# A graph network's four layers on one core: strips built in 96 of 128 chunks, and the second layer beside the last 32

## The chip, the cores and the metric

The kernel runs on one core of a Trainium2 chip. The core has a matrix engine (TensorE, PE in the profile; its weight loads are PEld), a vector engine (DVE), an activation engine (ACT), GpSimd (POOL), which issues the gathers here, and SyncE (SP), which issues other DMAs. Sixteen DMA engines serve all queues. The metric is the device time of one execution in microseconds (us).

## The reference

There are 8192 nodes of 32 features and 262144 edges, sorted by destination. Each of four layers computes a message per edge, sums the messages by destination node, adds them to x and normalises each row:

```python
x = _layernorm(x + _L0_gnn_ref(x, L0_gnn_weight, src, dst, edge_type_64), axis=-1)
x = _layernorm(x + _L1_gnn_ref(x, edge_index, edge_weight), axis=-1)
x = _layernorm(x + _L2_gnn_ref(x, edge_index), axis=-1)
x = _layernorm(x + _L3_gnn_ref(x, edge_index, edge_attr_4, edge_attr_32, L3_gnn_W1, ...), axis=-1)
# L0: segment_sum(x[src] @ weight[type], dst)     64 matrices of 32 x 32
# L1: segment_sum(x[src] * edge_weight, dst)
# L2: segment_sum(x[src], dst)
# L3: segment_sum(products of x[src], 4 numbers and an MLP of 32 numbers of the edge, dst) + a linear term
```

Layers 1 and 2 are products with one sparse 8192 x 8192 matrix each: the summed edge weights, and the counts of edges, from source to destination.

## The kernel before, in words

**Setup.** PE multiplies x by all 64 matrices of layer 0 and ACT stores the table in HBM (`rel_table`). DVE and PE find where each destination's edges begin, and POOL fetches each destination's 64 records into `csr`.

**Layer 0 and the strips.** Edges go in 128 chunks of 2048. For each chunk POOL issues 16 gathers of 128 rows (`gather`, L497, the DMA at L506) into one of four slots of `gathered`, once SP has loaded the chunk's indices (L426). PE's `scatter_chunk` (L786, matmul at L767) multiplies the rows by the one-hot of their destinations, and DVE's `add_chunk` (L1220, L1217) adds the sums to `acc` and frees the slot. In the same loop 128 strips of 64 destinations are built for layers 1 and 2. A strip has two halves. For each, DVE's `half_strip` (L1174) makes one-hots (L1182, L1185) and weighted ones (L1188) in one of two buffers, once PE is done with the half before the last, and PE's `strip_half` (L803, L817) makes four groups of products from it. A group gives weights and counts, which ACT's `strip_rows` (L580) copies out of PSUM as four bytes (L591) and as two (L592) and stores to `adj` and `counts` in HBM. For four strips at a time `prepare_slots` (L1146) and `take_slots` (L1162) on DVE, with a turn on PE between them (`turn_slots`, L795, L799), set up the keys. A loop of 32 rounds holds four chunks and four strips each: DVE issues half 0, then the sums of the chunk before and the next one-hot (`chunk_onehot`, L1193), then half 1; PE issues the scatter, half 0 and half 1.

**Layers 1 and 2.** A number on the chip, `dense_ok`, says whether every edge was found in the strips. If so, `normalise(0)` runs, SP's `load_strips` (L449, L461) reads the strips back in loads of 2 MB through six buffers, and PE's `dense_strips` (L855) multiplies x by them: layer 1 in float32, in four column groups of 32 (L884), layer 2 with x in three bfloat16 parts and the counts as float16 (L888). Eight strips at a time are summed over all sources, copied by ACT (L618), turned by PE (L867) and taken by DVE (L1328), and `normalise` follows (L1122 to L1133). If not, both layers gather and scatter as layer 0 does.

**Layer 3** gathers again, beside DVE's and PE's products for the edges. The change leaves it as it is.

Each engine runs its instructions in the order in which the code issues them, and waits on semaphores where the code says so; nothing plans the order but the code. The lines that set the order in a round are these:

```python
half_strip(s, 0, due(-4) if before else None, made(1))      # DVE, L1286
if before:
    add_chunk(0, c - 1, (s - 1) % SLOTS)
chunk_onehot(c, s)
half_strip(s, 1, due(0) if before else None, made(2))

scatter_chunk(0, c - 1, (s - 1) % SLOTS, rows_due)           # PE, L824
strip_half(0, due, ready)
scatter_extra(0, c - 1, (s - 1) % SLOTS)
strip_half(1, due, ready)
```

## Time and profile before

| what | us |
|---|---|
| median of 3 runs (lowest, highest) | 6640.05 (6638.01, 6651.38) |
| the profiled execution's own time | 6645.18 |
| its span | 6643.4 |
| setup, to the first half of a strip | 279.0 |
| layer 0 and strips, to the end of the last scatter | 2916.5 |
| layer 1, first load to last load landed | 2923.0 to 3625.2 |
| layer 2, products | 3654.8 to 3983 |
| layer 3, from the store of its rows | 4000.8 to the end |

Over the span PE is busy 78%, DVE 64%, POOL 60% and ACT 44%. Busy shares are means over stages with different limits, so each stage is read by itself. In the tables `x` is a count of instructions; PEclk is the granted clock of TensorE as a share of full speed; the DMA share is that of the core's 16 DMA engines.

### The profile page before, as it was taken

The numbers are of one execution on the slowest core, as the hardware profiler recorded it, in microseconds if no ns is written. First come the engines' busy times: TensorE is split into PE (matmuls) and PEld (weight loads), VectorE is DVE, ScalarE is ACT, GpSimd is POOL, SyncE is SP. The second block draws the span as 40 slices with busy tenths as digits, with TensorE's granted clock in tenths as the row PEclk, the third lists the DMA queues.
The fourth block names the chain that finished last, engine by engine and source line by source line (L and its number), as shares of the span: only waits on it lengthen the run. The fifth ranks groups of instructions, "written<-read, shape, count | busy, mean of one in ns | idle before, by whom it ended". The sixth has DMA issues, their size and how long they took to land.

```text
span 6643.4 us, 124961 instructions
## 1 busy us (share of the span) xinstructions
PE 5149.1 (78%) x43024; PEld 3994.4 (60%) x43025; DVE 4238.3 (64%) x7842; ACT 2910.6 (44%) x7150; POOL 4007.9 (60%) x4168
## 2 busy tenths in 40 slices
PE   6777776677777666765555777999999999999997
PEld 3366776667666666641111435777777777777776
DVE  4366666666666666630001006999999999999998
ACT  4444343344344333420000005666666666666665
POOL 0677777777777777730000006777777777777774
PEclk7555555555555555566676996888888888888887
DMA  9644444444444444469999991111111111111111
GB/s 273 264 172 167 166 167 166 167 167 179 159 181 167 167 166 166 169 253 387 387 387 386 376 366 35 28 28 29 28 28 28 30 28 28 30 28 28 28 30 21
DMA packets 512177, 1005.50 MB, mean 151 GB/s; under 512 B 180257, under 2 KB 247906, under 8 KB 478306
## 3 DMA queue, kind: packets, MB, share of 16 engines
q1 hardware_dynamic: 289890, 453.14, 19.7%
q10 hardware_dynamic: 88800, 475.02, 18.1%
q0 software_dynamic: 133120, 71.57, 5.9%
q8 instruction: 338, 5.54, 0.3%
q14 instruction: 29, 0.24, 0.0%
HBM read 521.51 MB, written 476.05 MB: 150 GB/s over the span
## 4 chain that ended last, share of the span: by engine, by line
POOL 58%; issue 20%; DMA 15%; PE 5%; DVE 1%; ACT 1%; POOLq 0%; SPq 0%; DVEq 0%; ACTq 0%
POOL gathered L506 58%; DMA arena<-adj 10%; DMA arena<-counts 4%; PE psum L710 1%; PE psum L884 1%; PE psum L888 1%; PE psum L767 1%; DMA rel_table<-arena 1%; ACT table_out L542 0%; DMA rel_table<-table_out 0%; PE psum L736 0%; DMA arena<-in_L_gnn_weight 0%; ACT arena L542 0%; PE psum L949 0%; DMA arena<-arena 0%
## 5 line engine op out<-in xcount | busy, mean ns | idle before, releaser
L506 POOL DMA_INDIRECT gathered<-x_rows,idx x2048 | 1941.9, 948 | 1730.9 <-issue 1730.9
L506 POOL DMA_INDIRECT gathered<-rel_table,idx x2048 | 2000.7, 977 | 633.0 <-issue 633.0
L591 ACT COPY arena<-psum 128x512 f32<-128x512 f32 x1024 | 604.3, 590 | 1587.5 <-PE psum L817 1533.8
L949 PE MATMUL psum<-w,arena 65*128 65x256 f32 x4096 | 1198.3, 445 | 2.2 <-DVE arena L1392 2.2
L949 PEld LDWEIGHTS psum<-w,arena 65*128 65x128 f32 x4096 | 889.8, 225 | 267.8 <-issue 139.7
L817 PE MATMUL psum<-arena 64*128 64x64 bf16 (+1 forms) x12288 | 535.8, 254 | 535.7 <-DVE arena L1188 496.1
L767 PE MATMUL psum<-gathered,arena 128*128 128x32 f32 x4096 | 795.8, 371 | 188.7 <-DMA gathered<-rel_table,idx 187.1
L767 PEld LDWEIGHTS psum<-gathered,arena 128*128 128x128 f32 x4096 | 783.3, 298 | 205.2 <-issue 191.3
L767 PE MATMUL psum<-arena 128*128 128x184 f32 x4096 | 889.4, 377 | 7.7 <-DVE acc L1217 7.7
L767 PEld LDWEIGHTS psum<-arena 128*128 128x128 f32 x4096 | 856.2, 236 | 44.6 <-issue 8.3
L817 PEld LDWEIGHTS psum<-arena 64*128 64x128 bf16 x12288 | 493.6, 119 | 577.6 <-issue 561.4
L669 ACT ACTIVATE arena<-gathered,sh 128x32 f32<-128x32 f32 x2048 | 448.1, 307 | 535.2 <-DMA gathered<-x_rows,idx 535.2
L1392 DVE TENSOR_TENSOR arena<-psum,arena 128x256 f32<-128x256 f32 x1536 | 670.7, 492 | 0.0
L1328 DVE COPY acc<-psum 128x128 f32<-128x128 f32 x32 | 9.3, 292 | 1014.8 <-PE psum L867 1014.8
L884 PE MATMUL psum<-arena,xn 128*32 128x512 f32 x2048 | 386.8, 896 | 297.6 <-DMA arena<-adj 282.0
L592 ACT CAST arena<-psum 128x512 f16<-128x512 f32 x1024 | 613.0, 599 | 0.0
L570 ACT ACTIVATE arena<-iota,key_all 128x128 f32<-128x128 f32 x2048 | 610.5, 387 | 3.1 <-DVEq L1269 3.1
L1217 DVE SCALAR_TENSOR_TENSOR acc<-psum,in_first,acc 128x32 f32 x128 | 32.1, 251 | 843.1 <-PE psum L767 843.1
L817 PE MATMUL psum<-table_out 64*128 64x64 bf16 (+1 forms) x12288 | 530.2, 255 | 47.8 <-ACT arena L592 35.5
L940 PE MATMUL psum<-arena,w 32*65 32x512 f32 x1024 | 400.7, 696 | 179.2 <-ACT arena L660 99.7
L817 PEld LDWEIGHTS psum<-table_out 64*128 64x128 bf16 x12288 | 488.6, 120 | 76.2 <-issue 58.9
L1406 DVE TENSOR_REDUCE arena<-arena 128x384 f32<-128x768 f32 x512 | 490.4, 958 | 0.0
(173 smaller groups left out, 5395.6 us busy)
## 6 DMA issues: line engine op xcount, KB each, us to landing
adj<-arena ACTq DMA_DIRECT2D x128, 2048.0 KB
arena<-adj SPq DMA_DIRECT2D x128, 2048.0 KB, 19.9
counts<-arena ACTq DMA_DIRECT2D x128, 1024.0 KB
arena<-counts SPq DMA_DIRECT2D x64, 2048.0 KB, 19.9
rel_table<-table_out ACTq DMA_DIRECT2D x16, 2048.0 KB, 7.4
rel_table<-arena ACTq DMA_DIRECT2D x16, 2048.0 KB
gathered<-rel_table,idx POOLq DMA_INDIRECT x2048
arena<-in_edge_attr SPq DMA_DIRECT2D x128, 256.0 KB
```

Source lines behind the costliest of these rows:

```text
L506: pool.indirect_dma_start(gathered[:, s, j, :], None, rows[l], bass.IndirectOffsetOnAxis(ap=idx[:, s, j:j + 1], axis=0),).then_inc(rows_in ...
L570: a = act.activation(onehot[:, s % 2, j, :], iota1[:, :], ACT.Square, scale=-1.0, bias=key_all[:, bass.ds(c * TILES + j, 1)])
L591: act.copy(w_to, made[:, 0]).then_inc(w_out, 1)
L592: act.copy(c_to, made[:, 1]).then_inc(c_out, 1)
L669: a = act.activation(z[:, s % 2, j, MUL:], gathered[:, s, j, :], ACT.Copy, scale=sh[:, s, j, 0:1])
L767: mm = pe.matmul(bank_s[:, 0:message.shape[-1]], onehot[:, s % 2, j, :], message, start=(j == 0), stop=(j == TILES - 1))
L817: mm = pe.matmul(psum[:, 2 * r + a, 2 * HIS * i:2 * HIS * i + both.shape[2]], oh_lo[h][rows_of, u, :], both[rows_of, g, :, j], start=(i == ...
L884: mm = pe.matmul(psum[F * g:F * g + F, banks + n % 2, :].rearrange("p (s d) -> p s d", d=STRIP_D), xn[:, hi, :], by_hi[:, k, :, :], start= ...
L940: pe.matmul(bank_h[q % 2][0:HID + 1, :], w1[F * q:F * q + F, :], edge_T[F * q:F * q + F, :], start=True, stop=True, tile_position=(F * q, ...
L949: mm = pe.matmul(pair[g % 2][:, WN * q:WN * q + WN], hidden[:, s % 2, q, P * g:P * g + P], w2[:, :], start=True, stop=True)
L1392: last = dve.tensor_tensor(prod_v[:, :, m], split(w[:, :, Q_END:WN], MUL), over_o(zs[:, tiles, ZC + m:5 * MUL:3], MUL), ALU.mult)
L1406: dve.tensor_reduce(split(to[:, :, MQ:MSG], 4), half.rearrange("p j n (k i) -> p j n i k", k=2), AX.X, ALU.add).then_inc(half_v, 1)
```

## The change

- The 128 strips are built beside the first 96 chunks: a round has three chunks and four strips, so that a scatter comes ahead of halves 0, 3 and 6 of eight. Three slots of rows are used in turn there, and one buffer for the one-hot. The last 32 chunks come after the strips are stored.
- While these 32 chunks run, layer 1 is multiplied source by source. Nodes are normalised in eight parts of 1024 as their chunks are done (`normalise_part`, on DVE and ACT). SP loads the weights of 8 strips by 8 blocks of sources per load through seven buffers; PE takes a set of two loads (32 matmuls of 256 columns, in four column groups) between scatters, 1.75 sets per chunk on average and the last ten after the last chunk. The sums of all strips stay in four banks of PSUM. ACT issues the index loads in this stretch.
- The counts are one byte: ACT casts them to an 8-bit float, they are stored as bytes, and PE reads them as 8-bit floats. A load of 2 MB holds twice as many, and the matmuls stay 1024 of 512 columns. DVE checks per pair of blocks that a source does not repeat too often within four places (`repeats`), with four compares and a reduce more in `prepare_slots`; `dense_ok` also requires this, and that the late chunks reach no node of a part that is normalised before them.
- The sums of layers 1 and 2 are added to x from PSUM, and x is no longer stored to HBM after layers 0 and 1.

The diff, cut to its core:

```diff
@@ -22,13 +22,20 @@
 GROUPS = 8
 SUPER = 8
 LOADS = 6
+TRIO = 3
+LATE = 32
+WIDE = 16
+LOADS_1 = 7
+COUNT_HI = 32
+REPEATS = 4
...
+        def load_slot(n):
+
+            return (n + 2) % LOADS
+
...
+        def sets_by(i):
+
+            return 7 * i // 4
 
...
+            def early_indices(c, s, due):
+
+                sp.wait_ge(slot_freed, due)
+                sp.dma_start(idx[:, s, :], key_i[:, bass.ds(c * TILES, TILES)]).then_inc(idx_in[s], 16)
+
...
-            stage(0)
+            with looped(sp, 0, ROUNDS) as it:
+                for s in range(TRIO):
+                    early_indices(it * TRIO + s, s, it * TRIO + (s + 2))
+            for s in range(TRIO):
+                early_indices(EARLY + s, s, EARLY + s + 2)
...
+            def load_weights(n):
+
+                part_hi, first = n // CHUNKS_IN, SUPER * (n % CHUNKS_IN)
+                if n >= LOADS_1:
+                    sp.wait_ge(strip_used[0], (n - LOADS_1) // 2 + 1)
+                sp.dma_start(load_1[n % LOADS_1].rearrange("p (s k) -> p s k", s=SUPER),
+                             adj[first:first + SUPER, :, SUPER * part_hi:SUPER * part_hi + SUPER, :]
+                             .rearrange("s p h d -> p s (h d)")).then_inc(strip_in[0][n % LOADS_1], 16)
+
+            def load_counts(n):
+
+                parts = HIS // COUNT_HI
+                first, part_hi = SUPER * (n // parts), COUNT_HI * (n % parts)
+                sp.wait_ge(*((strip_used[1], n - LOADS + 1) if n >= LOADS else (strip_used[0], load_after(n))))
+                k = load_slot(n)
+                sp.dma_start(load_in[k].bitcast(U8).rearrange("p (s k) -> p s k", s=SUPER),
+                             counts[first:first + SUPER, :, part_hi:part_hi + COUNT_HI, :]
+                             .rearrange("s p h d -> p s (h d)")).then_inc(strip_in[1][k], 16)
+
...
+
+            with looped(pool, 0, ROUNDS):
+                for s in range(TRIO):
+                    gather_chunk(0, s)
+            with looped(pool, 0, LATE // SLOTS):
+                for s in range(SLOTS):
+                    gather_chunk(0, s)
...
                     act.wait_ge(strip_made, due(n + 1))
                     act.copy(w_to, made[:, 0]).then_inc(w_out, 1)
-                    act.copy(c_to, made[:, 1]).then_inc(c_out, 1)
+                    act.copy(c_to, made[:, 1], saturate=False).then_inc(c_out, 1)
...
+            def late_indices(c, s, due):
+
+                act.wait_ge(slot_freed, due)
+                act.dma_start(idx[:, s, :], key_i[:, bass.ds(c * TILES, TILES)]).then_inc(idx_in[s], 16)
+
...
+            def wide_sums():
+
+                act.wait_ge(strip_used[0], SETS)
+                for m in range(4):
+                    for q in range(2):
+                        a = act.copy(wide_sum[:, m, :].rearrange("p (q a s d) -> p q a s d", q=2, a=2, s=SLOTS)[:, q],
+                                     psum[:, m, :].rearrange("p (q s a d) -> p q a s d", q=2, a=2, s=SLOTS)[:, q])
+                    a.then_inc(strip_out[0], 1)
+
...
+                for n in range(2):
+                    normalise_part(n)
+                with looped(act, 0, 5) as it:
+                    late_round(it)
+                    normalise_part(it + 2)
+                with looped(act, 5, LATE // SLOTS - 1) as it:
+                    late_round(it)
+                late_indices(CHUNKS - 1, SLOTS - 1, CHUNKS + 1)
+                normalise_part(7)
+                wide_sums()
+                normalise(1, store=False)
+                strip_sums()
+                normalise(2)
             with act.Else():
...
+            def strip_round(due, ready, chunk, rows_due, slots_due, first=False):
+
+                for h in range(2 * SLOTS):
+                    if h % TRIO == 0:
+                        s = (h // TRIO - 1) % TRIO
+                        known = not (first and h == 0)
+                        if known:
+                            scatter_chunk(0, chunk(h // TRIO - 1), s, rows_due(h // TRIO - 1))
+                    strip_half(h % 2, lambda n: due(GROUPS * (h // 2) + n), lambda n: ready(4 * (h // 2) + n))
+                    if h % TRIO == 0 and known:
+                        scatter_extra(0, chunk(h // TRIO - 1), s)
+                    if h == TRIO:
+                        turn_slots(slots_due)
+
+            strip_round(lambda n: n, lambda n: n, lambda k: k, lambda k: 16 * TILES,
+                        SLOT_LINKS * 2 + TAKE_LINKS, first=True)
             with looped(pe, 1, ROUNDS) as it:
-                for s in range(SLOTS):
-                    strip_chunk(it * SLOTS + s, s, lambda n: it * (GROUPS * SLOTS) + (GROUPS * s + n),
-                                lambda n: it * 16 + (4 * s + n), it * (16 * TILES) + 16 * TILES * (s > 0))
-                    if s == 1:
-                        turn_slots(it * (SLOT_LINKS + TAKE_LINKS) + (SLOT_LINKS * 2 + TAKE_LINKS))
...
+            def weight_set(i):
+
+                part_hi, m = i // SUPER, i % SUPER
+                if m == 0:
+                    pe.wait_ge(part_ready, part_hi + 2)
+                by_hi = []
+                for n in (2 * i, 2 * i + 1):
+                    pe.wait_ge(strip_in[0][n % LOADS_1], 16 * (n // LOADS_1 + 1))
+                    by_hi.append(load_1[n % LOADS_1].rearrange("p (s h d) -> p h s d", s=SUPER, d=STRIP_D))
+                for k in range(SUPER):
+                    for g in range(4):
+                        mm = pe.matmul(
+                            psum[F * g:F * g + F, m // 2, 4 * STRIP_D * (m % 2):4 * STRIP_D * (m % 2 + 1)]
+                            .rearrange("p (s d) -> p s d", d=STRIP_D),
+                            xn[:, SUPER * part_hi + k, :], by_hi[g // 2][:, k, 4 * (g % 2):4 * (g % 2) + 4, :],
+                            start=(part_hi == 0 and k == 0 and m % 2 == 0), stop=(part_hi == SUPER - 1 and k == SUPER - 1),
+                            tile_position=(0, F * g), skip_group_check=True)
+                mm.then_inc(strip_used[0], 1)
...
+            def turn_sums():
+
+                pe.wait_ge(strip_out[0], 4)
+                for m in range(SUPER):
+                    for a in range(2):
+                        for g in range(4):
+                            at = F * (2 * m + a)
+                            mm = pe.matmul(psum[:, g, at:at + F],
+                                           wide_sum[F * g:F * g + F, m // 2, 2 * P * (m % 2) + P * a:2 * P * (m % 2) + P * a + P],
+                                           stack[F * g:F * g + F, :], start=True, stop=True, tile_position=(F * g, 0))
+                mm.then_inc(strip_turned[0], 1)
...
+                        pe.wait_ge(strip_in[1][load_slot(load)], 16 * (load // LOADS + 1))
+                        by_hi = load_in[load_slot(load)].bitcast(F8).rearrange("p (s h d) -> p h s d", s=SUPER, d=STRIP_D)
+                        for k in range(COUNT_HI):
+                            hi = COUNT_HI * m + k
+                            mm = pe.matmul(psum[0:lanes, 2 + n % 2, :].rearrange("p (s d) -> p s d", d=STRIP_D),
+                                           x_parts[:, hi, :, :].rearrange("p k f -> p (k f)"), by_hi[:, k, :, :],
+                                           start=(hi == 0), stop=(hi == HIS - 1))
+                        mm.then_inc(strip_used[1], 1)
                         if m == 0 and n > 0:
...
+                    scatter_extra(0, EARLY + i, i % SLOTS)
+                    for n in range(sets_by(i), sets_by(i + 1) if i + 1 < LATE else SETS):
+                        weight_set(n)
+                turn_sums()
+                pe.wait_ge(parts_ready, 1)
+                count_strips()
             with pe.Else():
+                with looped(pe, 0, LATE // SLOTS) as it:
+                    for s in range(SLOTS):
+                        scatter_chunk(0, it * SLOTS + (EARLY + s), s, late_rows(s, it))
+                        scatter_extra(0, it * SLOTS + (EARLY + s), s)
...
+            def normalise_part(part_of):
+
+                blocks = bass.ds(part_of * SUPER, SUPER)
+                mean = st1[:, 0:SUPER].unsqueeze(2).to_broadcast([P, SUPER, F])
+                scale = st3[:, 0:SUPER].unsqueeze(2).to_broadcast([P, SUPER, F])
+                dve.wait_ge(part_ready, part_of + 1)
+                dve.tensor_tensor(cen_part, xn[:, blocks, :], acc[:, blocks, :], ALU.add).then_inc(part_steps, 1)
+                dve.wait_ge(part_steps, part_of * 4 + 1)
+                dve.tensor_reduce(st1[:, 0:SUPER], cen_part, AX.X, ALU.add).then_inc(part_steps, 1)
+                dve.wait_ge(part_steps, part_of * 4 + 2)
+                dve.tensor_scalar(st1[:, 0:SUPER], st1[:, 0:SUPER], 1.0 / F, None, ALU.mult).then_inc(part_steps, 1)
+                dve.wait_ge(part_steps, part_of * 4 + 3)
+                dve.tensor_tensor(cen_part, cen_part, mean, ALU.subtract).then_inc(part_sq, 1)
...
                 slots_made(dve.tensor_copy(slot_f[:, 2], bits.bitcast(F32)), due(8))
+
+                slots_made(dve.tensor_scalar(slot_i[:, 0], words, NODES - 1, None, ALU.bitwise_and), due(9))
+                for k in range(1, REPEATS + 1):
+                    same = dve.tensor_tensor(slot_same[:, k - 1, :, 0:SLOT - k], slot_i[:, 0, :, 0:SLOT - k],
+                                             slot_i[:, 0, :, k:SLOT], ALU.is_equal)
+                slots_made(same, due(10))
+                slots_made(dve.tensor_reduce(repeats[:, bass.ds(q, 1)],
+                                             slot_same.rearrange("p k b s -> p (k b s)"), AX.X, ALU.add), due(11))
 
             def take_slots(turn, due):
...
+            def strip_round(due, made, chunk, next_slots, first=False):
+
+                for h in range(2 * SLOTS):
+                    half_strip(h // 2, h % 2, None if first and h < 2 else due(GROUPS // 2 * h - GROUPS // 2), made(h + 1))
+                    if h % TRIO == 0:
+                        s = h // TRIO
+                        if not (first and h == 0):
+                            add_chunk(0, chunk(s - 1), (s - 1) % TRIO)
+                        chunk_onehot(chunk(s), s)
+                    if h == TRIO:
+                        next_slots()
 
...
-                strip_chunk(s, s, lambda n: GROUPS * s + n, lambda n: 2 * s + n, before=s > 0)
-                if s == 1:
-                    prepare_slots(1, lambda n: SLOT_LINKS + TAKE_LINKS + n)
+            strip_round(lambda n: n, lambda n: n, lambda k: k,
...
+                            lambda: prepare_slots(it + 1, slot_due))
+                take_slots(it + 2, lambda n: slot_due(SLOT_LINKS + n))
+            add_chunk(0, EARLY - 1, TRIO - 1)
+            dve.wait_ge(added[0], EARLY + 1)
+            chunk_onehot(EARLY, 0)
+            dve.wait_ge(strip_made, GROUPS * CHUNKS)
+            dve.tensor_reduce(found_col[:, 0:1], found[:, 0:ROUNDS], AX.X, ALU.add)
+            dve.tensor_reduce(found_col[:, 1:2], repeats[:, 0:ROUNDS], AX.X, ALU.max).then_inc(found_ready, 1)
+            dve.wait_ge(found_turned, 2)
+            link(dve.tensor_reduce(found_row[:, 0:1], bank_slot[0:1, 0:P], AX.X, ALU.add))
+            link(dve.tensor_reduce(found_row[:, 1:2], bank_slot[0:1, P:2 * P], AX.X, ALU.max))
+            link(dve.tensor_scalar(found_row[:, 2:3], found_row[:, 0:1], float(EDGES), None, ALU.is_equal))
+            link(dve.tensor_scalar(found_row[:, 3:4], found_row[:, 1:2], float(REPEATS), None, ALU.is_le))
+            link(dve.tensor_tensor(found_row[:, 2:3], found_row[:, 2:3], late_min[0:1, 3, 0:1], ALU.mult))
+            dve.tensor_tensor(dense_ok[:, :], found_row[:, 2:3], found_row[:, 3:4], ALU.mult).then_inc(dense_known, 1)
...
+            def late_chunk(c, s, following=True):
+
+                add_chunk(0, c, s)
+                if following:
+                    chunk_onehot(c + 1, s + 1)
...
             with dve.If(dense):
...
+                dve.wait_ge(x_loaded, 16)
+                for n in range(2):
+                    normalise_part(n)
+                with looped(dve, 0, 5) as it:
+                    late_round(it)
+                    normalise_part(it + 2)
+                with looped(dve, 5, LATE // SLOTS - 1) as it:
+                    late_round(it)
+                last_round()
+                normalise_part(7)
+                dve.sem_inc(sq_done, 2)
```

## Rows read from the trace of the kernel before

**Rows 1.** Busy us per stretch: length, PE, PEld, DVE, ACT, POOL, PEclk, DMA share, GB/s.
```profile
280.00:2917.00 2637.00, 1867.43 (x28768) 1777.57 (x28768) 1685.14 (x2144) 1051.97 (x2048) 2000.33 (x2048) 0.56 0.46 167
2924.00:3628.00 704.00, 408.82 (x2168) 91.30 (x2168) 16.50 (x23) 13.24 (x33) 0.00 (x0) 0.70 1.05 387
3655.00:3983.00 328.00, 246.86 (x1144) 138.49 (x1142) 4.37 (x15) 9.60 (x30) 0.00 (x0) 0.99 1.03 375
```

**Rows 2.** Costliest groups: line, engine, operation, count, busy us, mean ns, idle before.
```profile
L506 POOL DMA_INDIRECT gathered<-rel_table,idx x2048 | 2000.7, 977 | 633.0 <-issue 633.0
...
L767 PE MATMUL psum<-gathered,arena 128*128 128x32 f32 x4096 | 795.8, 371 | 188.7 <-DMA gathered<-rel_table,idx 187.1
...
L592 ACT CAST arena<-psum 128x512 f16<-128x512 f32 x1024 | 613.0, 599 | 0.0
```

**Rows 3.** Who waited for whom, 280 to 2917 us: us in total, times, longest.
```profile
PE psum L767 <- DMA gathered<-rel_table,idx: 187.1, 50, 10.3
```

**Rows 4.** Timeline of a chunk: start, length, engine, line, [idle before, releaser].
```profile
1628.83 0.35 DVE L1151 TENSOR_SCALAR slot_i<-arena 128x128 int32 x1
...
1631.89 2.29 DVE L1182 TENSOR_TENSOR table_out<-psum,slot_T 128x2048 bf16<-128x2048 f32 x1
...
1633.54 0.90 PE L799 MATMUL psum<-ident,slot_f 128*128 128x128 f32 x3
...
1634.46 7.01 PE L767 MATMUL psum<-gathered,arena 128*128 128x32 f32 x32
...
1644.71 2.28 DVE L1182 TENSOR_TENSOR arena<-psum,slot_T 128x2048 bf16<-128x2048 f32 x1
...
1649.43 2.28 DVE L1182 TENSOR_TENSOR table_out<-psum,slot_T 128x2048 bf16<-128x2048 f32 x1
1649.76 2.05 PE L817 MATMUL psum<-arena 64*128 64x128 bf16 x48 [3.91 <-DVE arena L1188]
...
1652.12 2.09 PE L817 MATMUL psum<-arena 64*128 64x128 bf16 x48 [0.31 <-ACT arena L592]
```

**Rows 5.** Busy time during three scatters, columns as in rows 1.
```profile
1655.60:1662.50 6.90, 6.90 (x33) 6.83 (x34) 0.00 (x0) 0.00 (x0) 5.38 (x6) 0.50 0.99 404
1738.00:1745.00 7.00, 6.99 (x34) 6.93 (x36) 0.00 (x0) 0.00 (x0) 5.48 (x6) 0.50 0.97 387
1758.10:1762.60 4.50, 4.49 (x34) 4.44 (x36) 2.53 (x5) 0.91 (x2) 3.58 (x4) 0.80 0.74 302
```

**Rows 6.** Groups of instructions by line, later stages: a reduce, and a turn.
```profile
L1401 DVE TENSOR_REDUCE arena<-arena 128x256 f32<-128x512 f32 x512 | 348.4, 680 | 0.0
...
L919 PE MATMUL psum<-w_self,group_xT 32*128 32x32 f32 x128 | 10.4, 406 | 6.8 <-ACT group_xT L648 6.8
```

**Rows 7.** Timeline where stages meet, columns as in rows 4.
```profile
279.04 2.29 DVE L1182 TENSOR_TENSOR table_out<-psum,slot_T 128x2048 bf16<-128x2048 f32 x1
...
2909.43 7.04 PE L767 MATMUL psum<-gathered,arena 128*128 128x32 f32 x32
...
2922.97 55.88 SPq L461 DMA_DIRECT2D arena<-adj  x12
...
3625.16 3.26 PE L884 MATMUL psum<-arena,xn 128*32 128x512 f32 x16 [3.50 <-DMA arena<-adj]
3628.50 0.65 ACT L618 COPY arena<-psum 128x256 f32<-128x256 f32 x2 [43.82 <-PE psum L884]
...
3654.75 19.37 PE L888 MATMUL psum<-arena,table_out 128*96 128x512 f16 x80 [24.48 <-DVE table_out L1349]
...
3674.77 13.99 PE L888 MATMUL psum<-arena,table_out 128*96 128x512 f16 x64
...
3689.41 7.09 PE L888 MATMUL psum<-arena,table_out 128*96 128x512 f16 x32
...
4000.78 0.37 ACTq L563 DMA_DIRECT2D x_rows<-xn  x1
```

**Rows 8.** DMA queue of the gathers: packets, MB, share of 16 engines.
```profile
q0 software_dynamic: 133120, 71.57, 5.9%
```

More of the change, by code:

```diff
@@ L554, in _, with normalise @@
                     table_store(g, k)
-            def normalise(l):
+            def normalise(l, store=True):
                 act.wait_ge(sq_done, 2 * l + 1)
@@ L1333, in _, with take_strips @@
+            def take_strips():
+                for n in range(CHUNKS // SUPER):
+                    dve.wait_ge(strip_turned[1], n + 1)
+                    blocks = xn[:, 4 * n:4 * n + 4, :].rearrange("p b f -> p (b f)")
+                    dve.tensor_tensor(blocks, blocks, psum[:, 6 + n % 2, 0:P], ALU.add).then_inc(strip_added[1], 1)
+                dve.wait_ge(strip_added[1], CHUNKS // SUPER)
+                dve.sem_inc(slot_freed, 2 * CHUNKS)
+            LINKS = 14
             dve.wait_ge(dense_known, 1)
@@ L1334, in _ @@
             dense = is_dense(dve)
+            before = chain[0]
             with dve.If(dense):
-                take_strips(1)
-            with dve.Else():
-                dve.wait_ge(weight_in, 16)
-                scatter_layer(1)
-            normalise(1)
-            dense = is_dense(dve)
-            with dve.If(dense):
+                dve.wait_ge(x_loaded, 16)
+                for n in range(2):
[8 more added lines that the diff above has]
+                dve.sem_inc(sq_done, 2)
+                dve.sem_inc(std_done, 2)
+                dve.sem_inc(x_ready, 1)
+                dve.wait_ge(strip_turned[0], 1)
+                normalise(1, by_gathers=False)
@@ L1349, in _ @@
                 dve.tensor_copy(x_parts[:, :, 2, :], rest).then_inc(parts_ready, 1)
-                take_strips(2)
-            with dve.Else():
+                take_strips()
+                normalise(2, by_gathers=False)
+                assert chain[0] <= before + LINKS, chain[0] - before
+                dve.sem_inc(setup, before + LINKS - chain[0])
+            chain[0] = before
+            with dve.Else():
+                with looped(dve, 0, LATE // SLOTS - 1) as it:
+                    late_round(it)
+                last_round()
+                normalise(0)
+                dve.wait_ge(weight_in, 16)
+                scatter_layer(1)
+                normalise(1)
                 scatter_layer(2)
-                dve.sem_inc(setup, 4)
-            normalise(2)
+                normalise(2)
+                assert chain[0] == before + LINKS, chain[0] - before
             link(dve.memset(acc[:, BLOCKS:, :], 0.0))
```

289 lines of the change are left out of this document (137 added, 152 removed).

## The prediction

> **What bounds the kernel now.** Read first the table of stages [rows 1]. Three stretches are touched by the change. From 280 to 2917 us the 128 chunks of layer 0 and the 128 strips run, with a DMA share of only 0.46 and POOL busy 2000 of 2637 us. From 2924 to 3628 the strips come back for layer 1, with a DMA share of 1.05 at 387 GB/s: DMA is the bound. From 3655 to 3983 the counts come back for layer 2, again at 1.03. Second, the costliest groups [rows 2]: one gather DMA holds POOL for 977 ns and leaves 633.0/2048 = 309 ns before the next, so 1.286 us; a chunk has 16, so 20.4 to 20.6 us, and 128 of them fill the 2637 us. POOL sets the first stage. Third, who waited for whom [rows 3]: PE waited for gathered rows 50 times, 187.1 us in all, only 1.46 us per chunk. So just under POOL's pace lies a second bound, and it decides this case.
>
> That second bound is the ping-pong of DVE and PE [rows 4]. PE scatters a chunk (1634.46, 7.01 us). DVE adds it and makes the next one-hot, and starts on half a strip at 1644.71, which is 3.24 us after the scatter's end. The next half follows 4.72 us later (1649.43). PE starts a half 5.05 us after DVE did (1644.71 to 1649.76) and needs 4.45 us for it (to 1652.12 + 2.09). The wait of 3.91 us in front of it, released by DVE, is the sign. With S for the scatter, a chunk with one strip costs S + 3.24 + 5.05 + 4.45 = S + 12.74. A round of four adds one turn of 0.92 us [rows 4]. S is 7.0 us where the granted clock is 0.50 (1.2 GHz) and 4.5 where it is 0.80 (a mix with 2.4 GHz) [rows 5]; the mean is 795.8/128 = 6.22 [rows 2]. The round is then 4 x 6.22 + 51.0 + 0.9 = 76.8 us. Measured: 2637/32 = 82.4 less 187.1/32 = 5.8 of waits for rows, 76.6. The chain is understood.
>
> **The change part by part: the first stage.** Now a round has four strips, three chunks and the slot work, and POOL needs only 3 x 20.4 = 61.1 us for it. The chain per round, in the order in which the new code issues it (halves 0 to 7, scatters ahead of halves 0, 3 and 6):
> - From the scatter at half 0 to that at half 3: S + 3.24, two halves of DVE in turn (4.72 + 5.05, the first hidden on PE by the second), 4.45 on PE: S + 17.5. The scatter covers DVE's half 0, and half 3 later.
> - From half 3 to half 6: the same, and the slot work in the middle, before PE's turn. The old eight steps took 3.06 us (1628.83 to 1631.89) [rows 4]. New are a mask and four compares of 128 elements, each bounded by 0.35 us as the first row of [rows 4], and a reduce of 512, 0.68 [rows 6]: 2.4 us (at least nothing, if they fell into waits; PE stands idle behind them, so they don't). S + 22.9.
> - From half 6 to the next half 0: S + 12.7. The second slot part (some 2 us) lies beside the scatter.
>
> Sum 3 S + 53.1. As POOL is no longer late, no scatter waits for rows; if the 50 that waited were slow (7.0), the other 78 average (795.8 - 350)/78 = 5.7. That gives 70.2 us per round, 9 more than POOL needs: **the bound passes from POOL to the DVE and PE chain**, and a third of the gain of leaving 32 chunks out of this stage is given back. PE alone would need 8 x 4.45 + 3 x 5.7 + 0.9 = 54 us, so it is the alternation, not the busy share, that bounds. ACT's copies (four pairs per half) stay behind PE if the cast to one byte costs what that to two does, 599 ns [rows 2]; I take this, with no gain below it and twice as the upper bound, which adds about 8 us to a round. The smaller stores (2.5 MB for 3 MB) are hidden either way, since the DMA share is 0.46.
>
> The first half starts at 279.04 [rows 7] and 2.4 later with the new steps, 281. 32 rounds of 70.2 are 2246: the scatter of chunk 95 starts at 2528 and ends at 2534. In the kernel before, the last scatter ends at 2916.5 and the first load issues at 2922.97 [rows 7], 6.5 later. The one-hot ahead, a second reduce and turn and three more links add about 4 (an estimate from the 0.35 us of [rows 4] and DVE's 2.2 us one-hot): first load at 2544.
>
> **The late stage.** 128 loads took from 2922.97 to 3625.16, 702 us [rows 7]. Beside them are now 32 chunks, of which three are already gathered. Their DMA time: queue q0 took 5.9% of 16 engines over 6643 us for 4160 DMAs [rows 8], 94 ns each of all sixteen, so 512 DMAs add 48 us. At 3.5 loads of 5.4 us a chunk (19 us) plus 1.5 for the gather, a chunk gets 20.5 us from DMA and 20.4 from POOL. PE needs 5.7 to 7.0 for the scatter and 1.75 sets of two loads at 3.26 us or so each [rows 7], 11.4: it fits, and the ring of seven buffers covers one scatter. DVE's normalise parts and ACT's eight small steps fall into waits, as DVE is busy only 16.5 of 704 us there [rows 1]. The idx loads, now on ACT's queue, are ahead by three chunks. So 750 us and the last set's 6.5: 3301. Below: 702, if the gathers find gaps. Above: 60 us more, if the 256-column matmuls of a set can't hide their weight loads and PE with scatter passes DMA's pace.
>
> **Between the layers.** Before: 3628.4 to 3654.75, 26.3 us [rows 7]. Three more pairs of copies (0.65 a pair [rows 7]) and a turn of 128 instructions instead of 8, at 10.4 us by a row of the same form [rows 6]: 37.6. Counts start at 3338.
>
> **The counts.** Half the bytes, 26 loads not yet in flight at 5.4 us: 141 us. But the matmuls stay 1024 of 512 columns. With data waiting, 64 took from 3674.77 to 3689.41 with the turn between [rows 7], 14.64, so 16 strips need 234 and with a slower start 236 us: PE takes over from DMA, and 328 us become 236, not half. The granted clock there is 0.99 [rows 1], 2.4 GHz. No row shows a one-byte operand; the bounds are half the time (then DMA decides, 75 us better) and twice (220 worse), and I take that of the two-byte row. The Trainium skill, "TensorE: Matmul & The Clock Gate", section "Weight-path perf modes", says that fp8 outside its double mode runs at the speed of bf16; by it the stage is PE-bound as above, and halved bytes can't halve it.
>
> Counts end at 3574. From 3983 to the rows' store at 4000.78 [rows 1, 7] one add of 2.3 goes: 15.3, so 3590. Behind it nothing changes. Against 4000.8 that is 411 us less: span 6643.4 - 411 = 6232, and the profiled execution's 6645.2 becomes 6234; the median shown is 5 lower. I round the small unknowns up and say **6240 us**.
>
> **The rivals.**
> - *POOL or a faster chain keeps the first stage.* If all scatters run at 4.5 us the round is 66.6, 115 us better: 6125. If DVE and PE overlap more than I read, the round is 61.1 and the time 6240 - 32 x 9.1 = 5950. For it: busy sums stay under 61 us. Against: the 3.91 us wait stands in front of nearly every second half. 10% for the first, 6% for the second.
> - *One-byte operands cost.* ACT's cast at twice: +8 us x 32 = 270, 6510. A one-byte matmul at half speed: 6460. Late PE overrun: 6300. Against: 512-element copies to four bytes and to two cost the same within 2%. Together 17%, most of it between 6320 and 6500.
> - *The slower side: gathers starve under full DMA.* In the late stage POOL's 29 remaining chunks share rings with seven loads of 2 MB. If a chunk took g us, the stage is 29 g + 90 (three chunks ahead, ten sets behind). It passes the kernel before from g = (750 + 400 - 90)/29 = 37 us, 1.8 times the pace now; at twice, 40.8, the time is 6240 + 29 x 40.8 + 90 - 750 = 6760. For it: no row has gathers beside loads. Against: with a DMA share of 0.99 at 404 GB/s, under stores, POOL was busy 5.38 of 6.90 us [rows 5], its usual 76 to 78%. 5%. The Trainium skill, "DMA: Bandwidth & Descriptors", section "Queues, rings and completion order", says each DMA engine goes round-robin over its queues packet by packet, so a gather waits for a packet and not for a 2 MB load; by it this rival falls.
> - *The test on the chip fails* (a late chunk reaching back, or repeats over four). Then layers 1 and 2 gather: 256 chunks of 20.4 us in place of some 1000, over 10000 us. The edges are sorted and random: 1%.
>
> **How the numbers follow.** Forecast 61%, its own band 6180 to 6330; faster rivals 16%; costlier bytes and late PE 17%; slower 6%. Range 6090 to 6470: it leaves out the POOL-paced case, the full ACT cost and the slower side, some 15 to 20%. About 0.2% (13 us) is what a measurement can tell from no change; faster 0.93, same 0.01, slower 0.06.
>
> **What would show it.** POOL idle between chunks until about 2530, PE's waits there released by DVE and none by gathered rows, rounds of 67 to 74 us; a DMA share near 1.05 for some 750 us with POOL busy beside it; then PE over 95% busy for some 236 us with the DMA share falling to zero before its end. Wrong if POOL is gapless in the first stage, if a chunk in the late stage is far over 21 us, if ACT's cast is over 0.7 us, or if 512 columns of counts take over 0.23 us.

## The result, and the profile after

| | us |
|---|---|
| before, median of 8 runs (lowest, highest) | 6646.7 (6638.0, 6653.7) |
| after, median of 8 runs (lowest, highest) | 6292.7 (6278.3, 6301.6) |
| after / before, 95% interval | 0.9467 [0.9456, 0.9479] |
| span of the profiled execution after | 6305.8 |

The change makes the kernel 354 us faster. The forecast was 6240, so 53 us too low. Its sum gave 6229 for the median, and 11 us were added for unnamed small terms, so the sum itself is 64 too low. The execution in the profile took 6307.6, some 15 us more than the median; the steps below are read from it.

The stages, columns as in [rows 1]: the early stage (strips and 96 chunks), the late one (32 chunks beside layer 1), its steady middle, and the counts.

```profile
281.00:2607.00 2326.00, 1689.38 (x27744) 1594.97 (x27744) 1655.01 (x2238) 1051.88 (x2048) 1548.03 (x1559) 0.57 0.43 157
2611.00:3372.00 761.00, 484.02 (x5056) 313.12 (x5056) 104.89 (x157) 7.02 (x17) 456.70 (x484) 0.74 1.05 367
2700.00:3200.00 500.00, 328.69 (x3456) 215.00 (x3456) 74.59 (x100) 2.87 (x8) 360.44 (x383) 0.75 1.06 365
3408.00:3645.00 237.00, 236.47 (x1144) 140.36 (x1144) 4.66 (x16) 9.70 (x31) 0.00 (x0) 0.99 0.65 231
```

In the early stage no column comes near its length: POOL fell from 76% to 67% of it, and no other engine took its place. The late stage is full of DMA; the counts are full of PE, with the DMA share down from 1.03 to 0.65.

The costliest groups, which answer to [rows 2], and the queue of the gathers [rows 8], from the page after:

```profile
q0 software_dynamic: 133120, 71.57, 6.1%
...
L558 POOL DMA_INDIRECT gathered<-rel_table,idx x2048 | 2010.9, 982 | 962.2 <-issue 638.5
...
L866 PE MATMUL psum<-gathered,arena 128*128 128x32 f32 x4096 | 734.8, 352 | 10.5 <-issue 4.0
...
L664 ACT CAST arena<-psum 128x512 fp8e4<-128x512 f32 x1024 | 611.3, 597 | 0.0
```

A gather costs POOL what it did, the cast to one byte takes 597 ns where that to two took 599, and POOL's idle time rose from 633.0 to 962.2 us. Who waited for whom from 281 to 2607 us, as in [rows 3]:

```profile
POOL gathered L558 <- DMA idx<-key_i: 296.5, 52, 9.8
PE psum L916 <- DVE arena L1356: 248.8, 65, 4.2
PE psum L916 <- DVE table_out L1356: 142.4, 34, 7.1
PE psum L916 <- ACT arena L664: 124.1, 313, 3.0
...
PE psum L898 <- DVE repeats L1327: 115.8, 32, 3.9
...
PE psum L866 <- DMA gathered<-rel_table,idx: 3.6, 1, 3.6
```

POOL is early now: it waits for indices, which are loaded when a slot is free. PE waited 187.1 us for gathered rows before and 3.6 after. What it waits for is DVE, 391.2 us for halves and 115.8 for the slot work. One round on the timeline, columns as in [rows 4]:

```profile
1609.36 7.03 PE L866 MATMUL psum<-gathered,arena 128*128 128x32 f32 x32
...
1619.63 0.21 DVE L1311 TENSOR_SCALAR slot_i<-arena 128x128 int32 x1
...
1622.55 0.88 DVE L1324 TENSOR_TENSOR arena<-slot_i 128x126 f32<-128x126 int32 x4
...
1624.29 0.90 PE L898 MATMUL psum<-ident,slot_f 128*128 128x128 f32 x3 [3.52 <-DVE repeats L1327]
1624.36 2.29 DVE L1350 TENSOR_TENSOR table_out<-psum,slot_T 128x2048 bf16<-128x2048 f32 x1
...
1629.42 2.05 PE L916 MATMUL psum<-table_out 64*128 64x128 bf16 x48 [4.22 <-DVE table_out L1356]
...
1638.52 6.42 PE L866 MATMUL psum<-gathered,arena 128*128 128x32 f32 x32
```

The slot work takes 1619.63 to 1624.36, 4.73 us; PE stands behind it and, 4.22 us more, behind DVE's next half. The points where stages meet, as in [rows 7]:

```profile
2599.76 7.04 PE L866 MATMUL psum<-gathered,arena 128*128 128x32 f32 x32
...
2612.80 22.84 SPq L500 DMA_DIRECT2D arena<-adj  x6
...
3372.54 5.64 PE L968 MATMUL psum<-arena,xn 128*32 128x256 f32 x64 [5.36 <-DMA arena<-adj]
...
3378.24 2.31 ACT L696 COPY arena<-psum 128x256 f32<-128x256 f32 x8 [102.20 <-PE psum L968]
...
3408.38 1.94 PE L1012 MATMUL psum<-arena,table_out 128*96 128x512 fp8e4 x4 [23.27 <-DVE table_out L1547]
...
3659.57 0.41 ACTq L627 DMA_DIRECT2D x_rows<-xn  x1
```

| step | forecast | measured |
|---|---|---|
| a round of the early stage | 70.2 | 72.4 |
| first load of the late stage | 2544 | 2612.8 |
| first load to the end of the last set | 757 | 765.4 |
| from there to the counts | 37.6 | 30.2 |
| the counts | 236 | 236.5 |
| store of layer 3's rows | 3590 | 3659.6 |

Up to the store of layer 3's rows the whole miss lies ahead of the first load, 69 us; what comes between the two cancels to 1. Layer 3 then took 2646.2 us, against 2642.6 before.

### The profile page after: what moved, and what is told of

It reads as the page before. It is cut to its first block, busy times and chain, and to the rows that moved or that the text cites. A ratio compares the mean times of both kernels' runs of the same rounds, so it can differ in the third digit from the quotient of the medians.

```text
span 6305.8 us, 129305 instructions
## 1 busy us (share of the span) xinstructions
PE 5061.8 (80%) x45073; PEld 4043.3 (64%) x45074; DVE 4296.9 (68%) x8085; ACT 2905.7 (46%) x7140; POOL 4018.4 (64%) x4168
## 4 chain that ended last, share of the span: by engine, by line
POOL 30%; PE 23%; issue 19%; DMA 13%; DVE 9%; ACT 4%; ACTq 1%; DVEq 1%; POOLq 0%; SPq 0%
POOL gathered L558 30%; PE psum L866 10%; DMA arena<-adj 10%; PE psum L916 6%; PE psum L1012 4%; DVE arena L1350 2%; ACT arena L664 2%; DVE arena L1356 1%; PE psum L809 1%; DMA table_out<-adj 1%; PE psum L968 1%; DMA rel_table<-arena 1%; DVE table_out L1356 1%; ACT arena L663 1%; DVE arena L1353 1%
## 5 line engine op out<-in xcount | busy, mean ns | idle before, releaser
L558 POOL DMA_INDIRECT gathered<-rel_table,idx x2048 | 2010.9, 982 | 962.2 <-issue 638.5
L916 PE MATMUL psum<-arena 64*128 64x64 bf16 (+1 forms) x12288 | 530.9, 254 | 296.2 <-DVE arena L1356 248.8
L866 PE MATMUL psum<-gathered,arena 128*128 128x32 f32 x4096 | 734.8, 352 | 10.5 <-issue 4.0
L866 PEld LDWEIGHTS psum<-gathered,arena 128*128 128x128 f32 x4096 | 719.2, 276 | 35.0 <-issue 24.5
L916 PE MATMUL psum<-table_out 64*128 64x64 bf16 (+1 forms) x12288 | 530.9, 254 | 220.7 <-DVE table_out L1356 142.4
L916 PEld LDWEIGHTS psum<-arena 64*128 64x128 bf16 x12288 | 490.9, 119 | 332.4 <-issue 321.4
L916 PEld LDWEIGHTS psum<-table_out 64*128 64x128 bf16 x12288 | 490.4, 119 | 262.5 <-issue 199.6
L664 ACT CAST arena<-psum 128x512 fp8e4<-128x512 f32 x1024 | 611.3, 597 | 0.0
L968 PE MATMUL psum<-arena,xn 128*32 128x256 f32 x3520 | 366.5, 534 | 251.3 <-DMA arena<-adj 197.1
L1069 PE MATMUL psum<-arena,w 32*65 32x512 f32 x1024 | 419.5, 739 | 158.1 <-ACT arena L759 99.9
L759 ACT ACTIVATE arena<-psum,bias 65x512 f32<-65x512 f32 x512 | 324.0, 678 | 339.4 <-PE psum L1069 339.2
```

The source lines that it names most:

```text
L558: pool.indirect_dma_start(gathered[:, s, j, :], None, rows[l], bass.IndirectOffsetOnAxis(ap=idx[:, s, j:j + 1], axis=0),).then_inc(rows_in ...
L664: act.copy(c_to, made[:, 1], saturate=False).then_inc(c_out, 1)
L866: mm = pe.matmul(bank_s[:, 0:message.shape[-1]], onehot_of(l, s)[:, j, :], message, start=(j == 0), stop=(j == TILES - 1))
L916: mm = pe.matmul(psum[:, 2 * r + a, 2 * HIS * i:2 * HIS * i + both.shape[2]], oh_lo[h][rows_of, u, :], both[rows_of, g, :, j], start=(i == ...
L968: mm = pe.matmul(psum[F * g:F * g + F, m // 2, 4 * STRIP_D * (m % 2):4 * STRIP_D * (m % 2 + 1)] .rearrange("p (s d) -> p s d", d=STRIP_D), ...
L1069: pe.matmul(bank_h[q % 2][0:HID + 1, :], w1[F * q:F * q + F, :], edge_T[F * q:F * q + F, :], start=True, stop=True, tile_position=(F * q, ...
```

## The experiments

Each compares with the changed kernel (6292.7) unless said otherwise. "Round" is the time from the first to the last start of a strip's products (L916), over 32; S is the busy time of the first stage's scatters over their number. An "issue" wait is one for which the profile shows no cause. Dots stand for lines of code or of a profile that are not shown.

**1. Does the order of DVE and PE bound the early stage?** DVE makes halves h and h + 1 ahead of the sums and the one-hot:

```diff
-                    half_strip(h // 2, h % 2, ...)
+                    if h % TRIO != 1:
+                        half_strip(h // 2, h % 2, ...)
                     if h % TRIO == 0:
-                        s = h // TRIO
+                        s, n = h // TRIO, h + 1
+                        half_strip(n // 2, n % 2, ...)
```

> Changed kernel, but DVE makes both halves that follow a scatter before it takes the scattered sums (halves 0 and 1, 3 and 4, 6 and 7). Theory A (the first stage is bound by the alternation of DVE and PE, 53.3 us plus three scatters, 72.4 us per round): with both halves ready PE runs scatter, half and half without a gap; by the same durations the chain falls to about 60 us, under POOL's 61.1, so POOL is the bound again and 32 x 11 = 350 us go: about 5940. Rival B (PE's own queue bounds: halves, scatters, turn and ACT's copies): no change, 6290. Rival C (the ring of three slots and its index loads bound, as POOL is seen waiting for indices): no change, 6290.

Measured: 6082.4 [0.9148, 0.9179 of before], 210 less; the direction of the first theory, 60% of its size. PE's waits from 281 to 2370 us, and its scatters:

```profile
PE psum L916 <- ACT arena L664: 122.4, 336, 1.5
PE psum L898 <- DVE repeats L1327: 119.5, 32, 4.0
...
PE psum L866 <- issue: 50.6, 32, 2.3
...
PE psum L916 <- ACT arena L663: 41.7, 51, 1.0
...
PE psum L916 <- DVE table_out L1356: 9.5, 2, 7.1
```

```profile
L866 PE MATMUL psum<-gathered,arena 128*128 128x32 f32 x3072 | 643.6, 389 | 53.5 <-issue 50.6 <-DMA gathered<-rel_table,idx 2.8
```

The waits for DVE's halves are gone, 391.2 to 9.8 us, so the alternation was the bound. Of these 381 us, 34 went to slower scatters (609.7 to 643.6), 40 to waits for ACT and 59 to PE's own issue; the last strip products start 238 us earlier. PE, busy 1725 of 2089 us and waiting 361 behind ACT, the slot work and its issue, is now the bound; halving POOL's work in this order (2) changes nothing in the round.

**2. Does POOL bound it?** Half of the gathers of layer 0, in the changed kernel, in the kernel before, and in the order of 1:

```diff
-                for j in range(TILES):
+                for j in range(TILES // 2 if l == 0 else TILES):
...
```

> Changed kernel with 8 of 16 gathers per chunk in layer 0 (the other half of the rows is left out; the scatter's matmuls stay). Theory A: POOL does not bound the first stage any more, so its rounds stay at 72.4 us within 1; in the late stage the DMA engines lose half of the gathers' 48 us, so 20 to 45 us less: 6250 to 6275. Rival (POOL or the ring still paces the first stage): rounds well under 70 us, 6100 or less.

> The kernel before with 8 of 16 gathers per chunk in layer 0 (the other half of the rows is left out). Theory A: POOL's 81.5 us per round of four chunks hid an alternation of 4 x 6.2 + 51.9 = 76.7 us; with POOL out of the way the round falls only to that, or to 77.5 if the scatters keep the mean of 6.35 us seen in the changed kernel: 32 x 4 to 5.5 us, 130 to 175 us less, about 6470 to 6515. Rival (PE's busy 58 us per round is the next bound): 32 x 23 us, some 740 less, 5900.

> The kernel with two halves ahead, and with 8 of 16 gathers per chunk in layer 0 (half of the rows left out). Theory: with two halves ahead POOL bounds the first stage at 61 to 62 us per round with the chain close under it at about 60; without POOL the round falls by 1 to 3 us, 30 to 100 less in the first stage, and 20 to 45 in the late stage. Rival (POOL far above the chain): 54 us per round or less, 220 less and more.

Measured: 6252.8 (40 less), 6395.3 (one run; 245 less than before) and 6045.3 (one run; 37 less than 1). In the changed kernel the round fell only from 72.4 to 71.6, no more than between executions of the same early stage (72.1 and 71.6 in the runs with half of the counts' products and of the weight loads, 6 and 7). In the order of 1 it went from 64.9 to 65.1. The late stage, from its first load to its last set, fell by 27 and 25 us. So POOL doesn't bound the first stage of either. In the kernel before it did, and what came next there is the chain: the first stage of that run, then its scatters:

```profile
280.00:2667.00 2387.00, 1798.73 (x28768) 1713.54 (x28768) 1680.04 (x2145) 1051.60 (x2048) 1022.27 (x1024) 0.56 0.46 178
```

```profile
L767 PE MATMUL psum<-gathered,arena 128*128 128x32 f32 x4096 | 731.0, 351 | 2.7 <-issue 1.6
```

The expectation, 130 to 175 less, took off little more than the waits for rows. S fell too, from 6.22 to 731.0/128 = 5.71, and by the prediction's form a round is 4 x 5.71 + 51.9 = 74.7 us; the whole stage over 32 is 2387/32 = 74.6. The form holds, and 5.7 is what a scatter cost in that order when no rows were late.

**3. The price of S.** Half of a scatter's products left out:

```diff
-                for j in tiles:
+                for j in (tiles[::2] if l == 0 else tiles):
...
```

> The changed kernel with the even eight of the 16 products of each first-layer scatter (the other half of the sums is left out; every gather stays). Theory of the prediction's chain: a round is 3 S + 53.3 us, with S the scatter (6.35 us as it ran); with half of the products S is about 3.2, the round 62.9, just above POOL's 62.2: 32 x 9.5 = 305 us less, 5985, and no less than 280 off if POOL comes first in some rounds. Rival: the scatters lie beside VectorE's work and not on the chain; the time then hardly moves (over 6200).

Measured: 5998.8 (one run), 294 less. S fell to 296.7/96 = 3.09 and the round to 62.6; 3 x 3.09 + 53.3 is 62.6. POOL meets it there:

```profile
L558 POOL DMA_INDIRECT gathered<-rel_table,idx x1543 | 1545.3, 1001 | 470.2 <-issue 470.2
```

Busy and issue time fill the 2015 us of that stage. The round fell by 9.8 us, which is three times the 3.26 that a scatter lost: a scatter stands on the chain with its full length, three times a round.

**4. ACT's stores.** ACT issues 256 stores in the early stage, and its copies free PE's banks. A strip's two stores on the timeline of the changed kernel:

```profile
1603.12 0.34 ACTq L666 DMA_DIRECT2D adj<-arena  x1
1603.56 2.39 ACTq L668 DMA_DIRECT2D counts<-arena  x1
...
1606.12 0.59 ACT L663 COPY arena<-psum 128x512 f32<-128x512 f32 x1 [2.68 <-issue]
...
1607.34 2.09 PE L916 MATMUL psum<-table_out 64*128 64x128 bf16 x48 [2.65 <-ACT arena L664]
```

SP issues them instead, between its loads of indices, in the changed kernel and in the order of 1:

```diff
-                act.dma_start(adj[bass.ds(c, 1)]..., stage_w[s % 2]).then_inc(w_stored[s % 2], 16)
+                sp.dma_start(adj[bass.ds(c, 1)]..., stage_w[s % 2]).then_inc(w_stored[s % 2], 16)
...
```

> The changed kernel in its own order, with one edit: SyncE issues the 256 stores of the strips instead of ScalarE. Theory: in this order the chain is the alternation of VectorE and PE, and ScalarE has room; of its issues only nine held PE up by more than 0.8 us in the early stage, 24.65 us in all, so at most 25 us go: 6265 to 6290 against 6290. Rival: ScalarE's issues cost here what they cost in the order with two halves ahead (47 us): about 6245.

> The kernel with two halves ahead, and the strips' stores issued by SP in place of ACT. In the changed kernel PE waited 9 times for 2.7 us each behind ACT while it issued stores, 25 us in all. Theory: where POOL bounds the first stage this is slack, so within 15 us of two halves ahead. Rival (ACT's issues are on the chain of the new order, once per strip): 50 to 100 us less.

Measured: 6214.5 [0.9341, 0.9368 of before], 78 less, and 6035.8 [0.9059, 0.9103], 47 less than 1. Both theories failed: the first allowed 25 and the second 15. The scatters in the early stage of the changed kernel, then of its twin with the stores on SP (busy us, mean ns), and the twin's wait for ACT:

```profile
L866 PE MATMUL psum<-gathered,arena 128*128 128x32 f32 x3072 | 609.7, 376 | 8.6 <-issue 4.0 <-DMA gathered<-rel_table,idx 3.6
```

```profile
L878 PE MATMUL psum<-gathered,arena 128*128 128x32 f32 x3072 | 546.8, 351 | 8.6 <-issue 4.5 <-DMA gathered<-rel_table,idx 3.2
```

```profile
PE psum L928 <- ACT arena L680: 93.6, 315, 0.4
```

The waits for ACT fell by 30.5 us, about what the theory gave to them. The rest is S: 62.9 us, from 6.35 to 5.70. Together 93, and the last strip products start 90.6 us earlier. That is 15 us more than between the medians, as the changed kernel's profile is of an execution 15 us above its median: the same early stage, unedited, had an S of 6.26 and 6.16 in the runs with half of the counts' products (6) and of the weight loads (7). S of 5.70 lies clear of these.

What a scatter takes goes with the granted clock. Two of the changed kernel, columns as in [rows 1]:

```profile
1567.90:1572.20 4.30, 4.30 (x37) 4.24 (x36) 0.20 (x1) 1.18 (x3) 1.89 (x2) 0.86 0.62 252
1609.36:1616.39 7.03, 7.03 (x37) 6.97 (x36) 0.00 (x0) 1.18 (x3) 5.27 (x6) 0.50 0.29 90
```

At 0.50 (1.2 GHz) throughout, a scatter takes 7.00 to 7.04 us. In the changed kernel 54 of the 96 ran so, with the stores on SP 30. Why the clock was higher there isn't shown. That the stores are issued on ACT doesn't settle S alone: in the kernel before with half of the gathers ACT issued them too, and S was 5.71; in the order of 1 taking them away moved S only from 6.70 to 6.54.

**5. PE's turn of the slots**, in the order of 1 with the stores on SP, one half later, and the same with half of the gathers:

```diff
-                    if h == TRIO:
+                    if h == TRIO + 1:
                         turn_slots(slots_due)
```

> The order with two halves ahead, stores issued by SyncE, and PE's three turns of the slots one half later in a round (after half 4 instead of half 3). Theory: in that order PE is the bound, at 64.1 us a round, and the wait for VectorE's preparation (109.0 us in 29 rounds, 3.8 us a round) stands in its path; without it PE alone would give 60.3 us, and POOL's 48 gathers, 1.30 us each with their issue (62.2 us a round), bound the round: 1.9 us less in each of 32 rounds, 60 us in all, 5975 against 6036. Rival A: the wait moves with the turn, as VectorE then makes its next halves later and PE waits for those: no change, 6036. Rival B: POOL's 31 us of waits for the indices stay on its chain (1.1 us a round): 63.2 us a round, 30 us less, 6005.

> The kernel with the turn later, with 8 of the 16 gathers of a chunk in the first layer (half of the rows are left out). Theory: POOL was the bound there, so the round now falls to PE's own 60.3 us: 32 x 1.9 = 61 us less than the kernel with the turn later, and some 28 us more in the late stage, as the half gathers gave in the earlier pair of that order: about 90 us less, 5885. Rival: PE or VectorE bound the kernel with the turn later, and only the late stage's 28 us go: 5945 to 6010.

Measured: 6018.2 [0.9045, 0.9073 of before], 18 less than in 4 where 60 were expected, and 5961.6 (one run). The intervals of 4 and of this run overlap, so the 18 are not clear of noise; the round fell from 63.8 to 63.0. POOL's gathers from 281 to 2310 us and two of PE's waits there:

```profile
L574 POOL DMA_INDIRECT gathered<-rel_table,idx x1558 | 1554.6, 998 | 474.7 <-issue 470.8 <-DMA idx<-key_i 4.0
```

```profile
PE psum L928 <- ACT arena L680: 120.1, 341, 1.4
PE psum L928 <- DVE arena L1368: 83.3, 33, 3.5
```

The 116 us behind the slot work are gone, but 83 came back one half later, most of what rival A said, and POOL has no gap left: 1554.6 + 474.7 fills 2029 us. With half of the gathers the round fell only from 63.0 to 62.5, and 27 us went in the late stage. So POOL (62.5 us for 48 gathers) and PE's chain without it (62.5) each lie half a us under the measured round; taking away POOL's work alone gives no more than that. This kernel, all gathers in place, has the lowest median of those that leave nothing out, 4.4% under the changed one.

**6. The counts.** Two-byte counts (64 loads of 2 MB in place of 32), and every second product of the counts left out:

```diff
-F8 = mybir.dt.float8e4
-U8 = mybir.dt.uint8
+F8 = mybir.dt.float16
+U8 = mybir.dt.float16
...
```

```diff
-                        for k in range(COUNT_HI):
+                        for k in range(0, COUNT_HI, 2):
...
```

> Changed kernel with the counts in two bytes again (float16, 64 loads of 2 MB in place of 32; the test for repeats stays). Theory: DMA bounds the products of layer 2 as in the kernel before, 328 us in place of 236: 92 more, 6385; the first stage stays within 10 us, as ACT's cast takes 0.60 us either way. Rival (the byte costs something in the first stage that the two bytes do not): less than 80 more.

> Changed kernel with every second matmul of layer 2 left out (512 of 1024; half of the sources are missing). Theory: PE is the bound there, 236.5 us; at half the matmuls (some 125 us with the turns) DMA takes over again with 26 loads of 5.4 us: 141 to 150 us, so 85 to 95 less: about 6200. Rival (something else, such as ACT's copies or the turns, paces it): less than 40 us less.

Measured: 6395.2 [0.9602, 0.9644 of before], 102 more where 92 were expected, and 6220.0 (one run), 73 less where 85 to 95 were. The counts of the first, of the changed kernel and of the second:

```profile
L1012 PE MATMUL psum<-arena,table_out 128*96 128x512 f16 x1024 | 233.9, 383 | 105.2 <-DMA arena<-counts 81.9 <-DVE table_out L1547 23.3
```

```profile
L1012 PE MATMUL psum<-arena,table_out 128*96 128x512 fp8e4 x1024 | 226.7, 383 | 23.3 <-DVE table_out L1547 23.3
```

```profile
L1012 PE MATMUL psum<-arena,table_out 128*96 128x512 fp8e4 x512 | 121.2, 394 | 45.7 <-DVE table_out L1547 23.3 <-DMA arena<-counts 22.4
```

Both types take 383 ns. Two bytes bring back 81.9 us of waits for loads; one byte has none; with half of the products loads are late again, at a DMA share of 0.96, and the stage takes 154.7 us. PE bounds this stage, with DMA 82 us behind.

**7. The late stage.** Half of the bytes of each weight load left out:

```diff
-                sp.dma_start(load_1[n % LOADS_1]...,
-                             adj[first:first + SUPER, :, ...])
+                sp.dma_start(load_1[n % LOADS_1]...[:, SLOTS:, :],
+                             adj[first + SLOTS:first + SUPER, :, ...])
```

> Changed kernel that loads only four of eight strips per load in layer 1 (1 MB for 2 MB; half of the strips is left out, the matmuls stay). Theory: DMA at a share of 1.05 bounds the late stage (760 us). With half the bytes POOL's 20.4 us per chunk takes over: 29 chunks, 592 us, and the last ten sets at PE's pace of 6 to 7 us, 65: about 660, 100 less, 6190. Rival (PE or the gathers pace it): within 30 us of 6290.

Measured: 6188.8 (one run), 104 less. PE's longest wait in the late stage of the changed kernel (2611 to 3372 us), then the late stage of this run, and what PE waits for in it:

```profile
PE psum L968 <- DMA arena<-adj: 216.1, 53, 9.1
```

```profile
2600.00:3252.00 652.00, 495.48 (x5024) 348.51 (x5024) 98.61 (x135) 4.31 (x12) 450.61 (x477) 0.72 0.65 216
```

```profile
PE psum L866 <- DMA gathered<-rel_table,idx: 148.2, 30, 8.0
...
PE psum L968 <- DMA arena<-adj: 9.3, 4, 3.7
```

DMA bounded the late stage. With half of the bytes it takes 667.0 us from its first load to its last set, 98 less, and then PE waits for the gathers of each chunk.

## Why the prediction was nearly right

- **The bound passes from POOL to DVE and PE: right.** Removing the alternation (1) gave 210 us, removing half of POOL's work (2) 40.
- **The chain's constant: right in sum, partly by luck.** 72.4 - 3 x 6.35 = 53.3 against 53.1. But the slot work took 4.7 us where the parts give 5.5, and ACT's stores, which the sum left out, added 0.9: with them on SP (4) the constant is 69.6 - 3 x 5.70 = 52.5.
- **S = 5.7: the step that failed.** It was mis-sized by 0.65 us; three scatters in each of 32 rounds are 62 of the 69 us missing at the first load. The prediction argued that scatters which wait for no rows average 5.7. In the kernel before that was nearly so: the 50 that waited took 6.83 us each in the mean, the other 78 took 5.83, and with half of the gathers, none waiting, all took 5.71. It did not carry over to the new order: with one wait for rows in 96 they ran at 6.35, 54 of them at a granted clock of 0.50 (1.2 GHz) throughout. Run 4 gave 5.70 by taking ACT's stores away.
- **ACT "stays behind PE": right for the cast** (597 ns), **wrong for the stores.** The sum had no term for the stores that ACT issues; a single store held ACT 2.39 us and PE 2.65, and the stores together cost the chain about 0.9 us a round in waits.
- **The late stage: right within 9 us**, and for its reason (7). The gathers did not starve: POOL issued them at 945 ns each, with loads and gathers at 365 GB/s, against 982 over all of the layer. The Trainium skill, "DMA: Bandwidth & Descriptors", section "Queues, rings and completion order", says that a DMA engine takes turns between its queues packet by packet; by it a gather waits for a packet and not for a load. The trace agrees: from 2611 to 3372 us PE waited 270 us for loads of weights and never for gathered rows.
- **Between the layers: 7.4 us too much.** The turn's 128 instructions took 4.51 us (L983), not 10.4. They have the shape of the row that the forecast took, but that row ran at a granted clock of 0.50 and this turn at 0.81.
- **The counts: right**, 236.5 against 236. The Trainium skill, "TensorE: Matmul & The Clock Gate", section "Weight-path perf modes", has fp8 outside its double mode run at bf16's speed; the 383 ns of both types agree, though that is float16 beside a one-byte moving operand.
- **The last 11 us: luck.** They were rounded up on no term, and brought 6240 closer to 6292.7 than the sum was.
- **The rivals.** None came: no starving gathers, no dearer bytes, no failed test. The faster first stage needed another order or another issuer of the stores (1, 4, 5).

What is open: why the clock in the scatters, and with it S, differs so between orders of the same work. S was 6.16 to 6.35 (changed, three executions of the same early stage), 6.21 (half of the gathers), 5.70 (stores on SP), 6.70 (order of 1), 6.54 (that with stores on SP) and 6.60 (turn later). Half of the gathers hardly moved it, so the traffic of gathers isn't it; the three orders with two halves ahead, in which PE waits least, had the slowest scatters. No run took the cause apart further.

## What to carry to other kernels

When a change lifts the bound of a stage, write the next chain as a sum with the length of its variable parts left as a letter; the constant is carried over well, and the letter is where the risk lies, here 1 us of S for 96 us of time. Where an engine frees another's buffers, try its transfers on an idle engine: with SP issuing the same 256 stores the kernel took 78 us less, though only some 30 of it by the waits that one could count. When two bounds lie close under the measured round, expect the second to take what the first gives, as in 5.

## What the runs showed of the hardware

- A scatter's time followed the granted clock: 7.0 us at 0.50 and 4.3 at 0.86, for the same 32 products. With the issue of stores moved from ACT to SP its products, which neither wait for the stores nor read them, took a mean of 351 ns in place of 376; the cause isn't shown.
- Most store issues on ACT were short, 222 of the 256 at most 0.5 us; the longest took 2.69 us, and the one of 2.39 left a hole of 2.68 us in ACT's copies, of which 2.65 reached PE. The Trainium skill, "DMA: Bandwidth & Descriptors", section "Issuing engines are not separate DMA queues", holds that starting DMAs on several engines saves the issuing sequencer's time alone, usually small beside the transfer. By it moving the stores would save little; the runs show that with ACT in PE's chain the move took off 47 to 78 us, about 30 of the 78 as waits behind ACT and the rest as faster scatters.
- Loads of 2 MB and the gathers beside them moved 365 GB/s at a DMA share of 1.06, against 387 for loads alone [rows 1]; a gather held POOL 945 ns there, against 977 in the first stage before [rows 2].
